# Mixed two-layer kernel, joint stage: GpSimd's product waits for VectorE's maxima, and the norms' addition moves ahead of the copy of scores

**Trace summary.** One profiled execution on the slowest core, in us unless ns is written; L12 is line 12 of the kernel. 1 busy time (PEld: TensorE's weight loads), 2 busy tenths in 40 slices (PEclk: granted clock), 3 DMA queues, 4 the chain that ended last, 5 costly groups with the idle time before them and its releaser, 6 DMA issues. The chain is left out here.

```text
span 1346.7 us, 28591 instructions
## 1 busy us (share of the span) xinstructions
PE 1171.7 (87%) x8326; PEld 940.9 (70%) x8326; DVE 979.9 (73%) x3556; ACT 817.7 (61%) x1993; POOL 649.2 (48%) x1096
## 2 busy tenths in 40 slices
PE   4999999999982799999999984888988988589993
PEld 3777778777761577777777763666767767489993
DVE  3777777777777777777777763788888888557873
ACT  2566665756651366666565652777777777457772
POOL 3343444434321255545454543366566564427876
PEclk9999999999986899999999996999999999889997
DMA  4424233242421122221222212343443433247662
GB/s 161 152 87 155 95 128 122 95 151 87 147 73 33 36 43 62 40 63 43 62 43 61 51 21 71 90 151 113 134 148 105 142 120 112 89 157 231 219 227 70
DMA packets 140733, 141.02 MB, mean 105 GB/s; under 512 B 18663, under 2 KB 119886, under 8 KB 140673
## 3 DMA queue, kind: packets, MB, share of 16 engines
q1 hardware_dynamic: 125248, 111.38, 25.9%
q0 software_dynamic: 14848, 26.77, 7.0%
q10 hardware_dynamic: 576, 2.15, 0.4%
HBM read 67.63 MB, written 62.13 MB: 96 GB/s over the span
## 5 line engine op out<-in xcount | busy, mean ns | idle before, releaser
L377 ACT ACTIVATE pr<-ps,nmx 128x256 f32<-128x256 f32 x256 | 117.9, 474 | 45.9 <-DVE nmx L424 45.7
L365 ACT ACTIVATE big<-ps,BHS 128x256 f32<-128x256 f32 x256 | 107.2, 470 | 61.4 <-PE ps L242 60.7
L242 PE MATMUL ps<-big,W 128*128 128x256 f32 x512 | 130.9, 401 | 5.6 <-ACT big L370 5.5
L255 PE MATMUL ps<-W,big 128*128 128x128 f32 x1024 | 130.8, 281 | 0.0
L255 PEld LDWEIGHTS ps<-W,big 128*128 128x128 f32 x1024 | 119.7, 192 | 13.9 <-ACT big L365 9.9
L2188 POOL DMA_INDIRECT out<-X,io x96 | 103.2, 1075 | 28.6 <-issue 28.6
L242 PEld LDWEIGHTS ps<-big,W 128*128 128x128 f32 x512 | 95.8, 197 | 26.9 <-ACT big L370 15.7
L424 DVE TENSOR_REDUCE nmx<-ps 128x2 f32<-128x512 f32 x128 | 82.4, 686 | 37.6 <-PE ps L277 37.1
L1003 POOL DMA_INDIRECT ffn<-big,si x64 | 93.7, 1465 | 26.5 <-issue 26.5
L432 DVE COPY pT<-ps 128x512 f32<-128x512 f32 x128 | 82.6, 686 | 9.8 <-PE ps L286 9.3
L510 POOL TENSOR_TENSOR big<-big,EPS 128x2 f32<-128x2 f32 x32 | 6.7, 211 | 154.9 <-DVE big L459 154.9
(11 more groups left out here) (287 smaller groups left out, 3380.6 us busy)
## 6 DMA issues: line engine op xcount, KB each, us to landing
srt<-big SPq DMA_DIRECT2D x16, 1584.0 KB, 5.7
X<-srt SPq DMA_DIRECT2D x24, 800.0 KB
big<-we SPq DMA_DIRECT2D x16, 768.0 KB, 7.2
big<-we SPq DMA_DIRECT2D x16, 384.0 KB, 3.4
X<-srt SPq DMA_DIRECT2D x24, 256.0 KB
big<-x SPq DMA_DIRECT2D x32, 128.0 KB, 2.2
X<-big SPq DMA_DIRECT2D x32, 128.0 KB, 2.1
xw<-big SPq DMA_DIRECT2D x32, 128.0 KB, 1.9
```

The costliest lines, as they stand in the source:

```text
L242: last = pe.matmul(pb[2 * g + f // 2][:, f % 2 * S:(f % 2 + 1) * S], W0[:, l, 512 + f * P:512 + (f + 1) * P], zT2[:, g, :], start=True, st ...
L255: last = pe.matmul(pb[4 + g][:, t * C:(t + 1) * C], hT[:, g, f, t * P:(t + 1) * P], W0[:, l, 1024 + f * C:1024 + (f + 1) * C], start=(f == ...
L365: act.activation(hT[:, g, f, :], pb[2 * g + half][:, f % 2 * S:(f % 2 + 1) * S], ACT.Silu, bias=BHS[:, l, f:f + 1], scale=GELU).then_inc(s ...
L377: last = act.activation(pr[:, g, h, t, :], pb[2 * g + h][:, t * S:(t + 1) * S], ACT.Exp, bias=nmx[:, g, h * TPU + t:h * TPU + t + 1], accu ...
```

**Timings so far.**

- median of 3 runs: 1350.44 us (1348.9 to 1350.79)
- profiled execution: 1348.5 us, span 1346.7 us
- mean granted clock: 0.953
- whole span, busy: PE 1171.7 us (87%), DVE 979.9 (73%), ACT 817.7 (61%), POOL 649.2 (48%)
- joint stage, 950 to 1060 us, busy of 110 us: PE 97.64, DVE 92.80, ACT 85.68, POOL 66.07
- GpSimd's product (L1369): x14, 1267/1276/1579 ns, first at 837.1, last at 1100.9 us
- its start in two neighbouring steps: 977.83 us and 999.33 us

**Reference program.**

```python
# end of the first layer
x = x + s * silu(ffn0(xn))                       # "x1"; s is the first mixer's result
xn = layernorm(x)
# second mixer, linear attention with K = 2 key sets, 16 heads of 8
q  = silu(q) + 0.5;  ks = silu(ks) + 0.5
q  = q  / (norm(q)  + 1e-6)                      # norm over the 8 elements of a head
ks = ks / (norm(ks) + 1e-6)
states = einsum('kbhnd,kbhne->kbhde', ks * scale, vs * scale)
out = layernorm(einsum('bhnd,bhde->bhne', q, prod(states, axis=0))) @ Wo.T + bo
# second gate: one of 32 experts for each token, and a shared expert
logits = xn @ gate_w
topk_ids = argmax(logits);  scores = sigmoid(max(logits))
sorted_x = (xn * scores)[argsort(topk_ids)]      # rows grouped by expert
shared_out = (silu(xn @ sg) * (xn @ su)) @ sd
```

**Modification.** On GpSimd, the product of `residual(j)` waits for the semaphore of the maxima of step j-2 (`best`), the step that it is issued in. On VectorE, the wait for the square roots, the addition of 1e-6 and the first page operation now stand ahead of the copy of scores; the reciprocals are issued one drain earlier, beside `pages_of`; `needed` stands between the two `normed` products, and one drain follows them instead of the drain ahead of them.

```diff
                     def residual(j, m):
                         pool.wait_ge(s["gsil"], j + 1)
+
+                        pool.wait_ge(s["top"], j - 1)
                         pool.tensor_tensor(gv[m], gv[m], X[:, pair_tiles(j), :], ALU.mult).then_inc(s["xm"], 1)
...
                     def step(k):
                         i, m, p = k.i, k.m, k.i - 1
                         q = 1 - m
+                        if k.cont:
+                            dve.wait_ge(s["nrm"], p + 1)
+                            dve.tensor_scalar(n2[:, :, :], n2[:, :, :], 1e-6, None, ALU.add)
+                            pages_up(q)
                         if k.begin:
                             scores(k)
                         if k.end:
                             result(k, 0, 7)
-                        if k.cont:
-                            pages_up(q)
                         dve.drain()
                         if k.cont:
-                            dve.wait_ge(s["nrm"], p + 1)
-                            dve.tensor_scalar(n2[:, :, :], n2[:, :, :], 1e-6, None, ALU.add)
+                            inverse(0)
+                            inverse(1)
                             pages_of(q)
                         if k.end:
                             slots(k)
                         dve.drain()
                         if k.cont:
-                            inverse(0)
-                            inverse(1)
+                            normed(0)
                             needed(q)
-                            dve.drain()
-                            normed(0)
                             normed(1)
+                        dve.drain()
+                        if k.cont:
                             given(q)
                         if k.begin:
                             best(i, m)
```

**Forecast.** The prediction took VectorE's in-order queue to carry most of the joint stage's chain, no engine being full. Scans 9.5 us plus norms 8 us made 17.5 us; two thirds, 12 us, gave 1338.5 us, range 1331 to 1345.5.

**After the run.** New time over old: 1.0013, so close to no change.

The changed kernel takes 1351.24 us (median of 30 runs, 1348.25 to 1353.87), the kernel before 1349.19 us in the same comparison (31 runs). The ratio is 1.0013 with a 95% interval of 1.0007 to 1.0018: about 0.13% slower, where 0.9% faster was forecast. The profiled execution has a span of 1350.4 us and a mean granted clock of 0.958.

What follows compares the result with a forecast made beforehand.

Steps and rivals of the forecast that it cites:

- The step that failed: GpSimd's product, held until the maxima: moves about half a microsecond in steps with a long scan, hardly at all in others.
- The half that was right: VectorE's scans in the joint stage: some 8 shrink by 1.19 us with the product held, about 9.5 us.
- The term that was too large: VectorE's wait for the logits: square roots' additions fit into it, one drain less, 0.5 us per step, 8 us.
- The rival that was named: Delayed product meets other VectorE work, square roots hold up scores' copy: 0.3 us in 16 steps, 1355 us; slower 0.03.

**Why the prediction was wrong.**

**The main cause.** In the kernel before, a 32-element scan of VectorE took 1.3 to 1.47 us instead of 0.28 in 9 of the 16 steps, because GpSimd's 1.27 us product of x1 ran beside it. The change frees the scan (0.28 us in all 16 steps, 10.5 us less in total), but the stall comes back at VectorE's next operation of that kind that lies in the product's time, the subtraction that opens `fresh`: its median goes from 184 to 1110 ns, 11.7 us more in total, and in the inner steps it takes 1.46 to 1.49 us, in every step of the loop instead of in every second. VectorE's list carries the step, so the steps within the loop grow from 20.20 to 20.80 us. With the subtraction and the count of pages moved ahead of two operations that read PSUM, and all else of the change kept, the subtraction took 0.19 us, the steps of the loop 19.65 us, and the kernel 0.9956 of the time before instead of 1.0013. That shows that the stall is the cost, and that it reaches the end.

**Why the product met the subtraction.** The new order puts the reciprocals (1.36 us) ahead of the copy of the slots that GpSimd's first indirect DMA waits for. Before, the copy stood ahead of them, 3.58 us before the scan; after, 2.37 us before it. GpSimd's list goes slots, two DMAs, product, so the product slides with the slots: it started 0.1 or 1.0 us behind the scan's start in alternate steps of the loop, and now starts 2.2 us behind it in each. With the page operation and the slots' copy put back ahead of the reciprocals, and all else of the change kept, the kernel took 1343.82 us against 1350.76 for the kernel before (ratio 0.9952).

**A second link, seen in the trace.** Late slots alone do not explain the 2.2 us. In the changed kernel's unrolled steps the copy comes as late, 2.40 us before the scan, and yet the product starts only 1.1 us behind the scan. There GpSimd's addition of 128x1 starts 0.01 us ahead of VectorE's first `normed` product:

```profile
1082.37 0.19 POOL L1391 TENSOR_TENSOR carrier<-carrier 128x1 f32<-128x1 f32 x1 [1.15 <-DVE ix L1843]
1083.12 1.23 POOL L1393 DMA_INDIRECT srt<-W,ix  x1 [0.56 <-issue]
...
1085.68 1.28 POOL L1371 TENSOR_TENSOR big<-big,X 128x512 f32<-128x512 f32 x1
```

```profile
1082.38 0.99 DVE L1716 SCALAR_TENSOR_TENSOR qkp<-qkp,W 128x768 f32<-128x768 f32 x1
```

In the loop it starts 0.07 or 0.32 us behind that product and takes 0.94 or 0.68 us instead of 0.19; the first DMA then starts 0.10 us behind the second `normed` product and takes 1.83 us instead of 1.23. So from the copy's start to GpSimd's product it takes 4.57 us in the loop and 3.55 in the unrolled steps. Why GpSimd's addition starts later behind the copy in the loop (0.32 or 0.57 us instead of 0.24) no run tells.

**The step that failed.** The prediction took the wait for the maxima as what sets the product's new start, "by about half a microsecond in those steps and hardly at all in the others". In the changed kernel that wait held only the first two of the 14 products. In the inner steps the slots set the start, and the product moved by 2.1 us where it had met the scan and by 1.2 us in the others; with the wait removed from the changed kernel the time stayed at 1.0011 of the time before. I had followed the moved operations along VectorE's own list, and had not asked which engine waits for the slots' copy that they pass. The half microsecond was too small even where the wait does set the start: with the wait alone, on the old order, the product moved by 1.1 us. And the sum put at nothing what the moved product would meet, which was 11.7 us at the subtraction.

**The half that was right.** The scans gave back 10.5 us where 9.5 were counted, and a product held behind the maxima does bring time while the slots stay early: the wait alone, on the old order of VectorE, gave 1344.88 us, ratio 0.9957, or 5.9 us. Much of the rest was given back, since the product's end now catches the subtraction in every step (median 421 ns instead of 184, 3.3 us in total) and the sum of x1 catches a cast of four elements (0.57 us, 3.0 us more in total).

**The term that was too large.** The norms' addition in the idle time before the scores was counted as 0.5 us for each of 16 steps, 8 us. With both parts and early slots an inner step takes 19.85 us, with the wait alone 20.01: 0.16 us. The whole kernels, 1343.82 and 1344.88 us, lie within each other's intervals (ratios 0.9937 to 0.9967 and 0.9943 to 0.997), so no gain of this part is clear of the noise. The timelines say why. From the copy of scores to the scan it takes 4.63 us before (993.74 to 998.37) and 4.40 after (953.68 to 958.08). Up to the reciprocals the new order does save about 0.6 us: from the result's addition at 953.53 to their start at 954.62 it took 1.09 us before, and after it 0.51 (953.89 to 954.40). But from the products `normed` to the scan it now takes 2.12 us (955.96 to 958.08) instead of 1.74 (956.21 to 957.95), with two operations of `needed` between them and a drain behind. VectorE's saved time is also partly a new wait, 0.32 us for the square roots and up to 0.17 for the logits, instead of 0.61 to 0.84 for the logits.

**The rival that was named.** The prediction's other side was that the delayed product would meet other VectorE work as badly as the scan and that the square roots would hold up the copy of scores, for 1355 us, with a chance of 0.03 for slower and 0.07 for within 0.2%. The first half came true, through the late slots; the second hardly, since the 0.32 us for the square roots took the place of a longer wait. The measured 0.13% lies in the class that was given 0.07. The trace before held a hint: in the steps where the product already ran late, the subtraction took 0.24 us instead of 0.18. The product ended 0.18 us after the subtraction's start there; started a microsecond later, it would have covered it wholly.

**Which operations block each other.** The scan and the subtraction, both with two inputs in SBUF, ended 0.09 and 0.06 us behind the product (979.20 against 979.11; 961.61 against 961.55). VectorE's two operations that read one input from PSUM took 0.42 and 0.68 us both beside the product (before, from 959.08 on) and ahead of it (after, from 959.21 on). The Trainium skill, in "SBUF — State Buffer", section "Who interferes with whom", says that a VectorE instruction with two SBUF inputs contends with a GpSimd instruction that reads SBUF, and in "SBUF: two separate sides" that the one which starts first holds the shared port pair for its whole length. The traces agree with the first by the rows just named. On the second, the recorded starts of the scan and of the subtraction lie 0.10 and 0.13 us ahead of the product's, and yet they are what waited, so these rows can't tell which engine asked first. GpSimd's addition of 128x1 beside the first `normed` product fits it: 0.19 us where it starts 0.01 us ahead, and where it starts 0.07 or 0.32 us behind, it ends 0.05 or 0.04 us behind that product's end.

**What stays open.** The step that leaves the loop took 22.48 us in the changed kernel's profile and 21.02 before. With the new wait removed, a step within the loop took 22.44 us with the same 2.44 us wait for TensorE. Such longer steps all hold a stretch of low granted clock: 0.63 from 1070 to 1074 us in the changed kernel, 0.70 from 1006 to 1010 with the wait removed, and in the kernel before 0.64 from 1022 to 1026 and 0.57 from 1062 to 1066, in steps of 21.04 and 21.02 us where the others with a long scan took 20.64. The kernel with early slots and the one with the wait alone have no such stretch and no such step within the loop. In the 4 us ahead of these stretches TensorE was busy for 2.1 to 2.4 us, but so it was in steps in which the granted clock stayed at 1.00 (2.07 us from 978 to 982 before). No run tells why the clock fell where it did, nor how much of the longer steps is its doing.

**What to carry to other kernels.**

Before an operation is moved past another in one engine's list, look for what other engines wait for in the stretch that it passes: here a copy of 128x4 elements, passed by 1.36 us of reciprocals, set back two DMAs and a product, and turned 0.5% of gain into 0.1% of loss. Where two engines block each other, holding one back moves the collision rather than removes it; list every operation of the other engine that lies in the new window, and place all of those that would block outside of it, behind or ahead of work that reads PSUM: where only the first was moved out far enough, the next one took the stall (1.33 us instead of 0.25).

**What the runs showed of the hardware.**

The blocking goes both ways. GpSimd's 128x1 carrier addition takes 0.19 us where VectorE is between such operations or starts the 0.96 us product `normed` 0.01 us behind it, and 0.68 to 0.94 us where it starts 0.32 to 0.07 us behind `normed`'s start. An indirect DMA's instruction on GpSimd takes 1.10 to 1.13 us where it starts ahead of `normed` (0.14 to 0.85 us, kernel before), 1.82 to 1.83 us in the changed kernel's eight inner steps, where it starts 0.10 us behind the second `normed`, and 1.88 us in two steps of the kernel with early slots, where it starts 0.05 to 0.06 us behind the first. A cast of 128x4 elements on VectorE takes 0.17 us by itself and 0.57 us beside GpSimd's sum of x1.
